# Each 512-column GpSimd operation of a selective-scan block issued as two of 256 columns

### Which function is being tuned?

```python
# x (4, 1024, 512), cond (4, 1024), d_inner 1024, d_state 16
xr, gate = jnp.split(x @ W_in.T, 2, axis=-1)
xr = xr + t_emb[:, None, :]
xc = silu(depthwise_causal_conv4(xr, W_conv) + b_conv)
xn = (xc - mu) / jnp.sqrt(var + 1e-05) * ln_g + ln_b
Bm, Cm, dt = jnp.split(xn @ W_xproj.T, 3, axis=-1)
dt = jnp.tanh(dt @ W_dt.T + b_dt) * 0.01
Ad = 1.0 + dt * -jnp.tanh(A_log)
Bd = Bm * jnp.minimum(jnp.linalg.norm(xn, axis=-1, keepdims=True), 1.0)
def step(h, inputs):
    ad, bd, xt, ct = inputs
    h = jnp.clip(h * ad[:, :, None] + bd[:, :, None] * xt[:, None, :], -10.0, 10.0)
    return (h, jnp.einsum('bd,bdh->bh', ct, h))
y = scan(step) + D * xn
out = x + y * silu(gate) @ W_out.T
```

### Which lines change?

Ten groups of GpSimd instructions of 512 columns are each issued as two instructions of 256 columns, one after the other; the second one signals. No wait and no order between groups is changed. The convolution helper is also used by VectorE twice, ahead of the scan, and is split there too. The four patterns of the diff, the others being like them:

```diff
-            eng.tensor_tensor(total[:, :].rearrange(by_tap, a=4, b=B), tp[:, :, 0, :, 0:T], tp[:, :, 1, :, 1:1 + T], ALU.add).then_inc(step, 1)
+            for pair in (slice(0, 2), slice(2, 4)):
+                last = eng.tensor_tensor(total[:, :].rearrange(by_tap, a=4, b=B)[:, pair], tp[:, pair, 0, :, 0:T],
+                                         tp[:, pair, 1, :, 1:1 + T], ALU.add)
+            last.then_inc(step, 1)
...
-            eng.tensor_tensor(total[:, :], total[:, :], two[:, :], ALU.add).then_inc(step, 1)
+            for cols in (slice(0, 256), slice(256, 512)):
+                last = eng.tensor_tensor(total[:, cols], total[:, cols], two[:, cols], ALU.add)
+            last.then_inc(step, 1)
...
-                pool.tensor_tensor(yg[kp][:, :, sl], y_sum[grp][:, :, :],
-                                   gate[kp][:, :, :].rearrange("p a (b t) -> p (a b) t", t=T)[:, :, sl],
-                                   ALU.mult).then_inc(gated, 1)
+                open_gate = gate[kp][:, :, :].rearrange("p a (b t) -> p (a b) t", t=T)
+                for rows in (slice(0, 16), slice(16, 32)):
+                    last = pool.tensor_tensor(yg[kp][:, rows, sl], y_sum[grp][:, rows, :], open_gate[:, rows, sl], ALU.mult)
+                last.then_inc(gated, 1)
...
-                    part = xn[:, 4 * quad:4 * quad + 4, :]
-                    pool.tensor_tensor(part, part, mean[:, :].unsqueeze(1).to_broadcast([P, 4, TOK]), ALU.subtract).then_inc(ln_step, 1)
+                    for pair in range(2):
+                        part = xn[:, 4 * quad + 2 * pair:4 * quad + 2 * pair + 2, :]
+                        last = pool.tensor_tensor(part, part, mean[:, :].unsqueeze(1).to_broadcast([P, 2, TOK]), ALU.subtract)
+                    last.then_inc(ln_step, 1)
```

More of the change, by code:

```diff
@@ L211, in conv @@
             by_tap = "p (a b t) -> p a b t"
-            eng.tensor_tensor(total[:, :].rearrange(by_tap, a=4, b=B), tp[:, :, 0, :, 0:T], tp[:, :, 1, :, 1:1 + T], ALU.add).then_inc(step, 1)
-            eng.tensor_tensor(two[:, :].rearrange(by_tap, a=4, b=B), tp[:, :, 2, :, 2:2 + T], tp[:, :, 3, :, 3:3 + T], ALU.add).then_inc(step, 1)
+            for pair in (slice(0, 2), slice(2, 4)):
+                last = eng.tensor_tensor(total[:, :].rearrange(by_tap, a=4, b=B)[:, pair], tp[:, pair, 0, :, 0:T],
+                                         tp[:, pair, 1, :, 1:1 + T], ALU.add)
+            last.then_inc(step, 1)
+            for pair in (slice(0, 2), slice(2, 4)):
+                last = eng.tensor_tensor(two[:, :].rearrange(by_tap, a=4, b=B)[:, pair], tp[:, pair, 2, :, 2:2 + T],
+                                         tp[:, pair, 3, :, 3:3 + T], ALU.add)
+            last.then_inc(step, 1)
             eng.wait_ge(step, n + 2)
-            eng.tensor_tensor(total[:, :], total[:, :], two[:, :], ALU.add).then_inc(step, 1)
+            for cols in (slice(0, 256), slice(256, 512)):
+                last = eng.tensor_tensor(total[:, cols], total[:, cols], two[:, cols], ALU.add)
+            last.then_inc(step, 1)
             eng.tensor_copy(tp[:, :, :, :, 0:HIST].rearrange("p a k b t -> p (a k b) t"),
@@ L220, in conv @@
             rows = total[:, :].rearrange("p (a t) -> p a t", t=T)
-            eng.tensor_tensor(rows, rows, conv_bias[:, 4 * quad:4 * quad + 4, :].rearrange("p a b -> p (a b)").unsqueeze(2)
-                              .to_broadcast([P, 16, T]), ALU.add).then_inc(step, 1)
+            bias = conv_bias[:, 4 * quad:4 * quad + 4, :].rearrange("p a b -> p (a b)").unsqueeze(2)
+            for part in (slice(0, 8), slice(8, 16)):
+                last = eng.tensor_tensor(rows[:, part], rows[:, part], bias[:, part].to_broadcast([P, 8, T]), ALU.add)
+            last.then_inc(step, 1)
             eng.wait_ge(step, n + 4)
@@ L791, in turn_gate @@
                     pool.wait_ge(dxn_ready, k + 1)
-                pool.tensor_tensor(y_sum[grp][:, :, :], y_sum[grp][:, :, :],
-                                   d_xn[kp][:, :, :].rearrange("p a (b t) -> p (a b) t", t=T)[:, :, sl], ALU.add).then_inc(y_summed, 1)
+                skip = d_xn[kp][:, :, :].rearrange("p a (b t) -> p (a b) t", t=T)
+                for rows in (slice(0, 16), slice(16, 32)):
+                    last = pool.tensor_tensor(y_sum[grp][:, rows, :], y_sum[grp][:, rows, :], skip[:, rows, sl], ALU.add)
+                last.then_inc(y_summed, 1)
                 pool.wait_ge(y_summed, k * 2 + (grp + 1))
@@ L805, in add_x @@
                 pool.wait_ge(res_loaded, (k + 1) * DMA)
-                pool.tensor_tensor(o_sb[kp][:, :], o_sb[kp][:, :], x_res[:, :], ALU.add).then_inc(out_ready, 1)
+                for cols in (slice(0, 256), slice(256, 512)):
+                    last = pool.tensor_tensor(o_sb[kp][:, cols], o_sb[kp][:, cols], x_res[:, cols], ALU.add)
+                last.then_inc(out_ready, 1)
             def c_weights(k, grp):
@@ L831, in scale @@
                 for quad in range(2):
-                    part = xn[:, 4 * quad:4 * quad + 4, :]
                     pool.wait_ge(ln_step, k * 2 + (3 + quad))
-                    pool.tensor_tensor(part, part, rstd[:, :].unsqueeze(1).to_broadcast([P, 4, TOK]), ALU.mult).then_inc(ln_done, 1)
+                    for pair in range(2):
+                        part = xn[:, 4 * quad + 2 * pair:4 * quad + 2 * pair + 2, :]
+                        last = pool.tensor_tensor(part, part, rstd[:, :].unsqueeze(1).to_broadcast([P, 2, TOK]), ALU.mult)
+                    last.then_inc(ln_done, 1)
             def splits(k):
@@ L840, in splits @@
                     pool.wait_ge(tok_ready, k * 2 + (3 + h))
-                    pool.tensor_tensor(x_tok[h][:, :], x_tok[h][:, :], parts[h][:, 0, :], ALU.subtract).then_inc(rem_ready, 1)
+                    for cols in (slice(0, 256), slice(256, 512)):
+                        last = pool.tensor_tensor(x_tok[h][:, cols], x_tok[h][:, cols], parts[h][:, 0, cols], ALU.subtract)
+                    last.then_inc(rem_ready, 1)
                 for h in range(2):
                     pool.wait_ge(mid_ready, k * 2 + (3 + h))
-                    pool.tensor_tensor(parts[h][:, 2, :], x_tok[h][:, :], parts[h][:, 1, :], ALU.subtract).then_inc(lo_ready, 1)
+                    for cols in (slice(0, 256), slice(256, 512)):
+                        last = pool.tensor_tensor(parts[h][:, 2, cols], x_tok[h][:, cols], parts[h][:, 1, cols], ALU.subtract)
+                    last.then_inc(lo_ready, 1)
             def c_times_p(k, np_):
```

### What did one profiled run look like?

One profiled execution on the slowest core, in us unless ns is written; L12 is line 12 of the kernel. 1 busy time (PEld: TensorE's weight loads), 2 busy tenths in 40 slices (PEclk: granted clock), 3 DMA queues, 4 the chain that ended last, 5 costly groups with the idle time before them and its releaser, 6 DMA issues.

```text
span 1673.6 us, 35071 instructions
## 1 busy us (share of the span) xinstructions
PE 1480.6 (88%) x11792; PEld 905.8 (54%) x11792; DVE 1502.3 (90%) x2394; ACT 1092.4 (65%) x2756; POOL 928.7 (55%) x828
## 2 busy tenths in 40 slices
PE   5689999999999999999999999999999999999875
PEld 4555555555555565555555555556555555555331
DVE  2389999999999999999999999999999999999993
ACT  4767666677766667766667776666777666677510
POOL 2355565656565665556565655556655656656411
PEclk8889999999999999999999999999999999999787
DMA  5111101110101111110111011011101011111100
GB/s 188 27 28 28 39 23 39 40 35 25 38 24 35 38 39 29 31 39 20 38 39 39 23 37 31 28 38 39 32 27 39 20 38 39 39 26 29 31 16 19
DMA packets 64665, 60.03 MB, mean 36 GB/s; under 512 B 24576, under 2 KB 51552, under 8 KB 64496
## 3 DMA queue, kind: packets, MB, share of 16 engines
q1 hardware_dynamic: 64624, 59.50, 12.7%
HBM read 23.81 MB, written 8.39 MB: 19 GB/s over the span
## 4 chain that ended last, share of the span: by engine, by line
DVE 79%; issue 13%; PE 2%; ACT 2%; POOL 1%; DVEq 1%; SPq 1%; DMA 0%; POOLq 0%; ACTq 0%
DVE g L771 37%; DVE w L762 37%; DVE par L725 1%; ACT taps L554 1%; DVE rs L701 1%; PE a_ps L305 1%; DVE rs L707 1%; DVE prod L714 0%; DVE tmp L721 0%; DMA mask_s<-mask_d 0%; DVEq L761 0%; PE b_ps L362 0%; POOL y_sum L792 0%; POOL yg L798 0%; PE a_ps L409 0%
## 5 line engine op out<-in xcount | busy, mean ns | idle before, releaser
L762 DVE SCALAR_TENSOR_TENSOR w<-xb,par,g 128x512 f32<-128x512 f32 x1024 | 768.8, 751 | 71.6 <-PE xb L326 11.4
L771 DVE TENSOR_SCALAR g<-w,par 128x512 f32<-128x512 f32 x1024 | 670.5, 655 | 27.2
L305 PEld LDWEIGHTS a_ps<-x_t,w_in_s 128*128 128x128 f32 x4096 | 524.7, 193 | 153.2 <-issue 106.5
L305 PE MATMUL a_ps<-x_t,w_in_s 128*128 128x128 f32 x4096 | 558.8, 280 | 25.3 <-ACTq L628 15.8
L326 PE MATMUL xb<-xs,sel_s 96*128 96x512 bf16 x1024 | 395.6, 387 | 117.5 <-DVE w L762 114.7
L362 PE MATMUL b_ps<-w_out_s,yg 128*128 128x512 f32 x512 | 275.0, 621 | 14.4 <-ACT rstd L596 11.0
L340 PE MATMUL y_ps<-g,cw 128*32 128x512 f32 x2048 | 280.4, 620 | 4.8 <-DVE g L771 4.8
L554 ACT ACTIVATE taps<-a_ps,vec_s 128x128 f32<-128x128 f32 x1024 | 270.8, 415 | 7.8 <-PE a_ps L305 7.8
L326 PEld LDWEIGHTS xb<-xs,sel_s 96*128 96x128 bf16 x1024 | 100.0, 98 | 308.4 <-DVE w L762 279.8
L212 POOL TENSOR_TENSOR cv<-taps 128x512 f32<-128x512 f32 x62 | 69.1, 1115 | 268.4 <-ACT taps L554 268.4
L362 PEld LDWEIGHTS b_ps<-w_out_s,yg 128*128 128x128 f32 x512 | 91.4, 193 | 119.7 <-issue 94.0
(11 more groups left out here) (91 smaller groups left out, 1658.1 us busy)
## 6 DMA issues: line engine op xcount, KB each, us to landing
xs<-parts SPq DMA_DIRECT2D x192, 128.0 KB, 2.4
x_in<-x_d SPq DMA_DIRECT2D x32, 256.0 KB
x_res<-x_d SPq DMA_DIRECT2D x32, 256.0 KB
out_d<-o_sb SPq DMA_DIRECT2D x32, 256.0 KB
w_in_s<-w_in_d SPq DMA_DIRECT2D x4, 512.0 KB, 7.5
w_in_s<-w_in_d SPq DMA_DIRECT2D x1, 2048.0 KB, 11.2
w_out_s<-w_out_d SPq DMA_DIRECT2D x1, 2048.0 KB, 16.1
prm<-pr SPq DMA_DIRECT2D x128, 12.0 KB, 1.8
```

What stands on the lines that cost most here:

```text
L305: mm = pe.matmul(a_ps[job_bank(k, kp, place)][:, TOK * s:TOK * s + TOK], w_in_s[:, c, col0 + chan(jh):col0 + chan(jh) + P], x_t[:, chunk_p ...
L762: dve.scalar_tensor_tensor(out=w[:, :], in0=xb[t % XB][:, :], scalar=par[kp][:, 0, t:t + 1], in1=g[:, (t - 1) % RING, :], op0=ALU.mult, op ...
L771: dve.tensor_scalar(g[:, t % RING, :], w[:, :], par[kp][:, 1, t:t + 1], par[kp][:, 2, t:t + 1], ALU.min, ALU.max).then_inc(clipped, 1)
```

### What were the times without the change?

| | before |
|---|---|
| median time (3 runs, 1675.12 to 1677.93) | 1676.91 us |
| the profiled execution: its span | 1673.6 us |
| VectorE (DVE) busy | 1502.3 us, 90% |
| TensorE (PE) busy | 1480.6 us, 88% |
| ScalarE (ACT) busy | 1092.4 us, 65% |
| GpSimd (POOL) busy | 928.7 us, 55%, 828 instructions |
| chain that ended last | DVE 79%, issue 13%, PE 2%, ACT 2%, POOL 1% |
| in that chain | DVE g L771 37%, DVE w L762 37% |
| L762, 1024 of them | 768.8 us, mean 751 ns |
| L771, 1024 of them | 670.5 us, mean 655 ns, min/median/max 446/546/1623 ns |

### Faster or slower?

Change in run time: +1.6%.

The kernel with the split operations takes 1703.7 us (median of 4 runs, 1702.69 to 1706.34) against 1676.57 us (with a fourth run of the kernel before, 1675.12 to 1677.93); the ratio is 1.0165, 95% interval 1.0151 to 1.018. It is slower, outside the range of the prediction and on the other side of it.

The account below looks back on a forecast made before the run. The scan on VectorE was taken to bound the kernel; shorter clip waits less 0.5 us for more meetings gave net about 1.2 us per chunk, 38 us over 32 chunks, so 1639 us, 8 times in 10 between 1602 and 1680 us.

Parts of the forecast that it names:

- VectorE's clip, when it starts while GpSimd is inside an operation, is held until that operation ends: Clip of L771 on VectorE: waits for GpSimd operations to end cost about 109 ns x 1024 = 112 us.
- halving shortens the long waits: Clip on VectorE: four waits of 0.56 to 1.0 us per chunk, 3.3 us together, fall to about 1.6 us.
- each extra GpSimd instruction costs 0.18 us: GpSimd: estimated fixed start of 0.18 us, over 20 extra instructions 3.6 us per chunk, for which it has room.
- the price of the more frequent meetings of clip and GpSimd: VectorE's clip against GpSimd: more instructions meet the clip more often, priced at 0.5 us per chunk.
- The strongest rival of the prediction: Back-to-back GpSimd: some 14 steps per chunk each wait 0.15 us more, about 1695 us; slower by over 0.2%: chance 0.16.

### Why was the prediction wrong?

That VectorE's clip, when it starts while GpSimd is inside an operation, is held until that operation ends: right, and all timelines read here show it. A clip alone lasts 0.55 us; a held one ends 0.27 to 0.29 us after the operation that holds it (with the convolution starting 0.06 us after a clip was issued, the operation ended at 835.85 and the clip at 836.14). The Trainium skill, page "SBUF — State Buffer", section "Who interferes with whom", has VectorE and GpSimd share a pair of SBUF ports under an exclusive lock that is kept for the whole instruction; the trace agrees, with these numbers.

That halving shortens the long waits, from 3.3 to 1.6 us per chunk of 32 steps: right and too cautious. At the four steps with the longest waits the clips lasted 1.54, 1.10, 1.29 and 1.53 us before and 1.00, 0.56, 0.76 and 0.55 us after, so what they have over 0.55 us fell from 3.3 to 0.7 us.

That each extra GpSimd instruction costs 0.18 us: right. 664 extra ones made GpSimd busy for 118.4 us more, 0.178 us each. The Trainium skill, page "GPSIMD Engine Reference", section "3.1 Elementwise — side-by-side cycle accounting", puts the dispatch of a VectorE instruction at about 156 ns and says that GpSimd has one software hop more; the measured 0.178 us is in line with that.

The step that failed is the price of the more frequent meetings of clip and GpSimd, which the sum took as 0.5 us per chunk, without a working, against 1.7 us of gain. It measured about 3.5 us, against 2.6 us of gain. The clips of all other steps got 2.6 us longer per chunk, which alone gives back what the four won; the small VectorE instructions, which the prediction left out, took 3.71 us per chunk in place of 2.97; and some 0.2 us is idle time of VectorE. The number of clips that last over 0.6 us went from 222 to 428, while their mean excess fell from 0.51 to 0.26 us, so the clip's total stayed at 655 and 654 ns.

The main cause of the measured 27 us is this: a pair of halves occupies GpSimd longer than the whole operation (2 x 691 ns against 1115 ns for the first convolution sum), and where GpSimd runs back to back about twice as many clips, and the small VectorE instructions with them, now start while GpSimd is inside an operation. Per chunk this cost 1.1 us at scan steps 15 to 20 and 22, 1.9 us at steps 26 to 31 and 0, and 0.5 us at steps 6 and 9 to 11; the four steps with the longest waits gave back 2.5 us. The end of the chunk lost most: its seven steps took 336.8 us of the kernel before and 392.9 us after, +56.1 us, while all the others together took 30.2 us less. There the clips met GpSimd just as an operation ended before the change, and inside one after it. There too three of the small VectorE instructions stand between the scan's own, so that one step has to pass GpSimd twice.

The length of the pair was tested: with the same boundaries, and each half cut from 256 to 224 columns, the kernel took 1656.16 us, 47.5 us less than the full change and 20 us less than the kernel before, though GpSimd was busy for longer than before (973.4 against 928.7 us); with halves of 192 columns it took 1650.06 us. Both leave out part of the work, so they are no better kernels. They show that neither the boundary in the middle nor the number of instructions is by itself a loss, and that the last 32 columns of each half decide between gain and loss. Whether they do so as time added to the pair or by where they put the next operation against the clip isn't separated: with whole operations of 448 columns, shorter and no more in number, the kernel took 1702.88 us, so placement alone can cost as much as the full change did.

The strongest rival of the prediction, some 14 steps where GpSimd runs back to back that each wait 0.15 us more and bring the kernel to about 1695 us, came true in kind and nearly in size. Those steps, 15 to 20, 22, 26 to 31 and 0, lost 2.9 us per chunk where the rival had 2.1 us. In a sum over steps 15 to 25 it hardly shows (0.1 us), because the vanished wait at step 21 hides it.

Four explanations fell. Late data for the scan: the idle time ahead of the multiply-add rose by 4.9 us only, and with the layer norm, skip and gate split alone, the operations in the path of the next chunk's data, the kernel took 1674.85 us, no difference. TensorE's clock: with the convolution, bf16 splits and residual split alone its mean granted clock was 0.975 to 0.976, no lower than in the kernel before, and the kernel took 1713.54 us. GpSimd's occupation alone: with whole operations of 448 columns it was busy for 832.9 us, the least of all kernels, and the kernel took 1702.88 us. And that the loss at the end of the chunk needs the operations there to be split: with exactly those put back whole the kernel took 1706.56 us. In that kernel, as after the full change, the last convolution starts 1.8 us behind the beginning of step 26, where before the change it started 0.01 us behind it, since ScalarE's results reach GpSimd at a later point of the scan.

Of the ten kernels compared, the one before has the shortest steps 26 to 0, 10.57 us per chunk; every other arrangement, one with less work too, has 10.84 to 12.62 us. So it stands at a favourable place. Its operations there take 1.1 to 1.6 us, about as long as a scan step of 1.4 us; that this is why the place is favourable is argued, not shown. That the halved kernel leaves this place is shown; which arrangement would lose how much there can't be told from sums of lengths, and the forecasts made from such sums in four runs missed by 14 to 59 us. This much stays open: no run here gives a rule for where the phases settle.

### What carries over to other kernels?

Where two engines have to take turns, as VectorE and GpSimd do here, the cost can't be read from the length of an operation or from the busy time of the other engine alone; what counts is where in an operation each request lands, and in a loop that repeats it lands there turn after turn. A forecast has to put the new durations on the timeline of one turn of the loop and count the new meetings, the small instructions among them, and not only shorten the old waits; and a rival that the forecast can put a number on (here 2.1 us per chunk) belongs into its sum. When a split adds a fixed cost per piece, test it with pieces cut short, and at more than one length, since a single length can be luck of placement.

### What did the runs show of the hardware?

A clip that is issued first can still lose. Its record began 0.06 us ahead of the GpSimd operation (834.68 and 834.74), and it waited for all of that operation, 1.46 us in place of 0.55. So which of the two goes first is settled later than the clip's record begins; since a held clip ends 0.29 us after the operation and a free one lasts 0.55 us, an estimate of that delay is 0.55 - 0.29 = 0.26 us. The multiply-add of the scan never waited: mean 751 ns in all of these kernels. Of the instructions of 32 columns, TENSOR_TENSOR and TENSOR_SCALAR did (447 to 595 ns and 254 to 588 ns between before and after), while RECIPROCAL stayed at 343 ns. A GpSimd operation waits as well: in the kernel with small operations added, one of 8 columns took 0.20 us when no clip was in its way and 0.38 us when a clip that had been held went first.
